# Attention slots of a fused block: the first pass of the next Q moved ahead of the value products

## The chip, the cores and the metric

One core of one Trainium2 chip. The time is the device time of one execution in microseconds. The kernel before was timed three times: 749.01 us median, 747.11 to 750.24.

## What is computed

The input x is 8 sequences of 512 tokens with 512 features. A context of 8 x 120 rows feeds a cross attention, and a gated feed-forward layer with ternary weights and 8 bit activations follows:

```python
q = heads(layernorm(x) @ Wq + bq) / sqrt(32)        # 16 heads of 32
k = heads(ctx @ Wk + bk); v = heads(ctx @ Wv + bv)
scores = where(mask == 0, -1e20, q @ k.T)           # 512 x 120 for each head
x = x + (softmax(scores) @ v) @ Wo + bo
w_q = clip(round(w * s), -1, 1) / s                 # s = 1 / mean(abs(w)) of gate, up and down
a_q = round(a * 127 / amax_row) / (127 / amax_row)
x = x + bitlinear(silu(bitlinear(h, w_gate)) * bitlinear(h, w_up), w_down)   # h = layernorm(x), inner 2048
```

## The kernel before

Every engine has its own instruction list, written out by hand; engines wait for each other on semaphores only, and each runs its list in order. The attention is cut into 32 slots, s = 0 to 31. Slot s is four heads (one group of 128 features) of one sequence: batch s // 4, group s % 4. After the slots the feed-forward layer runs tile by tile (32 tiles of 128 tokens) to the end. The change touches the slots alone.

Products that need more than the precision of one pass are split into a high and a low part: a projection of Q is three passes of four matmuls (`wq_hi*xn_hi`, `wq_lo*xn_hi`, `wq_hi*xn_lo`, `project_q`, L697), the output projection likewise (`project_o`, L764), the scores three passes of four and a fourth with the mask (`head_scores`, L712 and L716). ScalarE writes the high part when it empties a PSUM bank, VectorE the low part.

A slot on TensorE, in order: the scores of slot s in four banks SC; the transpose of an x tile (`turn_x`, L664, bank PJ); from slot 5 on the output projection of an earlier tile (bank OX); the transpose of the partial maxima (`turn_max`, L726, bank DEN); the value products and the denominators of slot s-1 (`value_product`, L744 into PV and L748 into DEN); the first pass of Q of slot s+1 (PJ); the matmuls that take the maxima out of the scores (`take_max`, L733, into SC); the other two passes of Q; K and V of slot s+2 (`project_kv`, L674 and L677). In slots 0 to 4 there is no output projection; Q of slot s+1 is done whole, in OX, right after the scores, and K and V go to PJ.

Three kinds of matmul tiling alternate here. The projections and the transposes use the whole array (128*128), scores and `take_max` four row tiles (32*128), value products and denominators four column tiles (120*32).

VectorE in a slot: 16 x 4 maxima of the scores (`maxima`, four at L1153), the low part of x^T (`split_x`, L1125), the maxima's high and low part (`split_max`, L1161 to L1169), in slots from 5 the first residual sum (L1193), the division of slot s-1 by its denominators (`attention_out`, L1176 to L1186, four operations), the statistics of the layer norm of x tile s+7 (`norm1`, L1111), the low part of Q (L1130), the low part of K and the bias of V (L1136, L1145).

ScalarE: high part of x^T (L925), high part of Q (L939), four exponentials (L960), high part of the attention output (L953), in slots 1 to 4 a quarter of the high part of Wo (`high_wo`, L944), high part of K (L932). In slots 0 to 5 it also sums the absolute values of four chunks of the feed-forward weights (`sum_abs`, L917): three before the exponentials, the fourth at the slot's end. From slot 8 on it turns one weight chunk a slot into ternary form.

GpSimd: the maxima spread over 512 columns (`spread_max`, L566), the low part of Wo in slots 1 to 4 (L548), from slot 4 the bias of the residual (L544), the low part of the attention output (`low_att`, L556), the normalising of x tile s+7 (`rstd1_of` and `norm1_apply`, L529 to L536). Tiles 4, 5 and 6 are normalised before slot 0.

SyncE issues all loads and stores, slot by slot; the chunks of weights for `sum_abs` go through four buffers, so the load of chunk n waits for the sum of chunk n-4. Wo is loaded in slot 0 behind the x load that waits for the transpose of tile 4.

In slot 7 TensorE adds the sums over partitions (L791, bank PJ, after the scores) and waits until VectorE has read them (L1272).

## Time and profile before

| | us |
|---|---|
| median of three runs | 749.01 |
| lowest, highest | 747.11, 750.24 |
| the profiled execution | 747.75 |
| its span in the trace | 746.0 |
| PE busy | 724.4 (97%) |
| DVE busy | 571.2 (77%) |
| ACT busy | 488.9 (66%) |
| POOL busy | 300.5 (40%) |
| start of the scores of slots 0, 1, 2, 3, 4, 5, 6, 7, 8 | 20.49, 31.19, 40.54, 51.37, 61.69, 72.01, 85.61, 97.44, 112.28 |
| start of the scores of slots 12, 13 | 159.59, 171.41 |
| start of the scores of slot 31 | 384.16 |

PE is TensorE, DVE VectorE, ACT ScalarE, POOL GpSimd, SP SyncE. The times are from the start of the span. A row of a timeline joins neighbouring instructions of one kind: its second number runs from the start of the first to the end of the last, and the matmuls' ends overlap the next row, so the length of a group is read as the distance to the start of the next one.

### The profile page before, as it was taken

The numbers are of one execution on the slowest core, as the hardware profiler recorded it, in microseconds if no ns is written. First come the engines' busy times: TensorE is split into PE (matmuls) and PEld (weight loads), VectorE is DVE, ScalarE is ACT, GpSimd is POOL, SyncE is SP. The second block draws the span as 40 slices with busy tenths as digits, with TensorE's granted clock in tenths as the row PEclk, the third lists the DMA queues.
The fourth block names the chain that finished last, engine by engine and source line by source line (L and its number), as shares of the span: only waits on it lengthen the run. The fifth ranks groups of instructions, "written<-read, shape, count | busy, mean of one in ns | idle before, by whom it ended". The sixth has DMA issues, their size and how long they took to land.

```text
span 746.0 us, 13496 instructions
## 1 busy us (share of the span) xinstructions
PE 724.4 (97%) x4182; PEld 416.1 (56%) x4182; DVE 571.2 (77%) x1235; ACT 488.9 (66%) x680; POOL 300.5 (40%) x340
## 2 busy tenths in 40 slices
PE   8898989999999999999999999999999999999997
PEld 7565666767676676766655444444444444444443
DVE  6687767787777778766776688888888888888874
ACT  3688435556555555655554678888788777887873
POOL 4555736555454655532665122333223332233300
PEclk9999999999999999999999999999999999999999
DMA  9967342534444353437277356555565555555552
GB/s 313 367 217 283 112 133 95 170 119 149 134 134 155 115 170 103 137 113 270 100 242 251 99 114 155 150 139 127 128 154 147 138 126 130 152 145 142 128 99 81
DMA packets 126790, 116.32 MB, mean 156 GB/s; under 512 B 87967, under 2 KB 88991, under 8 KB 126743
## 3 DMA queue, kind: packets, MB, share of 16 engines
q1 hardware_dynamic: 126455, 115.72, 52.5%
q8 instruction: 26, 0.43, 0.2%
q14 instruction: 21, 0.17, 0.1%
q10 hardware_dynamic: 288, 0.00, 0.0%
HBM read 72.18 MB, written 23.07 MB: 128 GB/s over the span
## 4 chain that ended last, share of the span: by engine, by line
PE 81%; POOL 5%; ACT 4%; issue 4%; DVE 4%; DMA 3%; SPq 0%; POOLq 0%; DVEq 0%; ACTq 0%
PE bank L859 13%; PE bank L764 12%; PE bank L843 12%; PE bank L845 12%; PE bank L697 11%; PE bank L744 4%; PE bank L712 3%; PE bank L748 3%; PE bank L674 3%; PE bank L677 3%; DMA w_abs<-in_w_all 3%; PE bank L664 2%; PE bank L733 2%; ACT hid L1049 1%; ACT gate L1042 1%
## 5 line engine op out<-in xcount | busy, mean ns | idle before, releaser
L843 PE MATMUL bank<-w_tern,xq_b 128*128 128x512 bf16 x512 | 194.0, 379 | 3.3 <-DVE hid L1316 2.2
L845 PE MATMUL bank<-w_tern,xq_b 128*128 128x512 bf16 x512 | 194.0, 379 | 0.0
L960 ACT ACTIVATE probs<-bank 128x512 f32<-128x512 f32 x128 | 66.1, 603 | 108.5 <-PE bank L733 108.4
L859 PE MATMUL bank<-w_tern,hid_t 128*128 128x512 bf16 x512 | 129.8, 379 | 0.0
L1042 ACT ACTIVATE gate<-bank,s_gu 128x512 f32<-128x512 f32 x128 | 86.5, 677 | 54.1 <-PE bank L845 53.7
L1316 DVE TENSOR_TENSOR hid<-bank,gate 128x512 f32<-128x512 f32 x128 | 88.1, 688 | 37.6 <-ACT gate L1042 35.1
L572 POOL TENSOR_TENSOR ve<-mv,consts 128x1 f32<-128x1 f32 x32 | 6.1, 191 | 214.8 <-DVE mv L1202 214.8
L1319 DVE TENSOR_REDUCE hmax<-hid 128x1 f32<-128x512 f32 x128 | 87.8, 686 | 4.4
L843 PEld LDWEIGHTS bank<-w_tern,xq_b 128*128 128x128 bf16 x512 | 50.0, 98 | 69.8 <-issue 12.3
L1049 ACT ACTIVATE hid<-hid,consts,hq 128x1024 f32<-128x1024 f32 x62 | 76.6, 1235 | 13.7 <-DVE hq L1333 13.7
L1153 DVE TRANSPOSE_TENSOR_REDUCE part<-bank 128x16 f32<-128x512 f32 x128 | 80.2, 684 | 6.5 <-PE bank L716 6.5
L859 PEld LDWEIGHTS bank<-w_tern,hid_t 128*128 128x128 bf16 x512 | 50.1, 98 | 60.2
L845 PEld LDWEIGHTS bank<-w_tern,xq_b 128*128 128x128 bf16 x512 | 50.1, 98 | 57.0
L556 POOL TENSOR_TENSOR att_lo<-rden,att_hi 128x512 fp32r<-128x512 f32 x32 | 41.3, 1291 | 83.2 <-ACT att_hi L953 83.2
L1057 ACT ACTIVATE hid_q<-hid,consts 128x1024 bf16<-128x1024 f32 x62 | 71.2, 1148 | 2.5
L580 POOL TENSOR_SCALAR z<-xl,mv,rstd 128x512 f32<-128x512 f32 x32 | 66.6, 2082 | 0.1
L536 POOL TENSOR_SCALAR x_in<-x_in,mv,rstd 128x512 f32<-128x512 f32 x28 | 58.3, 2082 | 2.9
L566 POOL TENSOR_TENSOR spread<-mm,near 128x512 fp32r<-128x512 f32 x32 | 33.5, 1048 | 64.4 <-DVE mm L1169 64.4
L925 ACT ACTIVATE xn_hi<-bank 128x512 fp32r<-128x512 f32 x32 | 19.2, 600 | 38.5 <-PE bank L664 38.5
L1130 DVE SCALAR_TENSOR_TENSOR q_lo<-bank,bq_sb,q_hi 128x512 fp32r<-128x512 f32 x32 | 24.0, 749 | 25.9 <-ACT q_hi L939 25.8
L544 POOL TENSOR_TENSOR x_res<-x_res,bo_sb 128x512 f32<-128x512 f32 x32 | 40.9, 1284 | 0.0
L697 PE MATMUL bank<-xn_hi,wq_hi 128*128 128x512 f32 x128 | 38.9, 426 | 0.3 <-ACT xn_hi L925 0.3
(112 smaller groups left out, 1282.3 us busy)
## 6 DMA issues: line engine op xcount, KB each, us to landing
w_abs<-in_w_all SPq DMA_DIRECT2D x24, 512.0 KB, 5.9
w_raw<-in_w_all SPq DMA_DIRECT2D x24, 512.0 KB, 5.2
x_in<-in_x SPq DMA_DIRECT2D x32, 256.0 KB, 3.2
x_res<-in_x SPq DMA_DIRECT2D x32, 256.0 KB, 3.2
x_d<-x SPq DMA_DIRECT2D x32, 256.0 KB, 2.1
xl<-x_d SPq DMA_DIRECT2D x32, 256.0 KB, 2.7
x_b<-x_d SPq DMA_DIRECT2D x32, 256.0 KB, 3.1
out_y<-y_out SPq DMA_DIRECT2D x32, 256.0 KB, 2.0
```

Source lines behind the costliest of these rows:

```text
L580: nc.gpsimd.tensor_scalar(z[:, two, :], xl[:, four, :], mv2[:, four, 0:1], rstd2[:, four:four + 1], ALU.subtract, ALU.mult).then_inc(z_out, 1)
L697: mm_ = nc.tensor.matmul(where[:], w_part[:, m, c, :], x_part[b % 2][:, c, :], start=(k == 0 and c == 0), stop=(k == 2 and c == KC - 1))
L764: mm_ = nc.tensor.matmul(where[:], a_part[:, b % 2, m, j * P:(j + 1) * P], w_part[:, m, :], start=(k == 0), stop=(k == len(O_PARTS) - 1))
L843: nc.tensor.matmul(gates[:], xq_b[:, four, c, :], w_tern[:, unit_place(u), c, :], start=(c == 0), stop=(c == KC - 1))
L845: mm_ = nc.tensor.matmul(ups[:], xq_b[:, four, c, :], w_tern[:, unit_place(FU + u), c, :], start=(c == 0), stop=(c == KC - 1))
L859: mm_ = nc.tensor.matmul(YB[two][:], hid_t[:, four, quarter * KC + c, :], w_tern[:, unit_place(2 * FU + quarter), c, :], start=(quarter == ...
L1042: nc.scalar.activation(gate[:, u % 2, :], (where or GB[u % 2])[:], ACT.Silu, scale=s_gu[:, four, 0:1])\
L1049: nc.scalar.activation(hid[:, two, cols], hid[:, two, cols], ACT.Identity, scale=hq[:, two:two + 1], bias=consts[:, 5:6]).then_inc(hid_rou ...
L1057: nc.scalar.activation(hid_q[:, two, cols], hid[:, two, cols], ACT.Identity, bias=consts[:, 2:3]).then_inc(hid_cast, 1)
L1153: nc.vector.tensor_reduce(part[:, hl, 0, :], SC[hl][:].rearrange("p (j r) -> p j r", r=32), AX_X, ALU.max, apply_transpose=True).then_inc( ...
L1316: nc.vector.tensor_tensor(hid[:, two, cols], (where or UB[u % 2])[:], gate[:, u % 2, :], ALU.mult)\
L1319: nc.vector.tensor_reduce(hmax4[:, two, u:u + 1], hid[:, two, cols], AX_X, ALU.max, apply_absolute_value=True).then_inc(hid_max, 1)
```

## The change

- In slots 5 to 30 the first pass of the next Q stands right behind `turn_max`, and `take_max` right behind the denominators.
- The setup no longer transposes x tile 4 and normalises only tiles 4 and 5. Slot 0 does Q of slot 1, tile 4, the maxima's transpose, and K and V of slot 2 (bank PV) ahead of `take_max`. Slot 1 transposes tiles 5 and 6.
- GpSimd normalises tile s+6 in slots 0 to 5, right behind the maxima; from slot 5 on tile s+7 at the slot's end, as before. VectorE's statistics follow, and from slot 5 they stand behind the low part of Q.
- ScalarE does the sums of chunks 0 to 2 and 4 to 6 behind the exponentials of slots 0 and 1, the quarters of Wo in slots 0 to 3, and in slots 1 to 4 the high part of K right behind the exponentials.
- The sum over partitions moves from the scores of slot 7 to behind the last Q pass of slot 7, into DEN; VectorE reads it after the statistics there, and `turn_max` of slot 8 waits for that.

```diff
--- before.py
+++ after.py
@@ -608,7 +608,7 @@
             nc.gpsimd.tensor_scalar(bq_sb[:], bq_sb[:], DH ** -0.5, 0.0, ALU.mult, ALU.add).then_inc(setup_pool, 1)
             rstd1_of(2)
             rstd1_of(3)
-            for n in (4, 5, 6):
+            for n in (4, 5):
                 rstd1_of(n)
                 norm1_apply(n)
@@ -616,6 +616,9 @@
                 spread_max(s)
                 if 1 <= s < 5:
                     low_wo(s - 1)
+                if s <= 5:
+                    rstd1_of(s + 6)
+                    norm1_apply(s + 6)
                 if 4 <= s < 31:
                     residual(s - 4)
                 if s == 30:
@@ -629,7 +632,7 @@
                     norm2_apply(s - 28, s % 2)
                 if s > 0:
                     low_att(s - 1)
-                if s + 7 < NS:
+                if 5 <= s < NS - 7:
                     rstd1_of(s + 7)
                     norm1_apply(s + 7)
@@ -723,6 +726,8 @@
                     pe.wait_ge(den_step, (s - 2) * 4 + 1)
                 elif s == 0:
                     pe.wait_ge(q_lo_out, 1)
+                if s == 8:
+                    pe.wait_ge(w_step, 1)
                 nc.tensor.transpose(DEN[:, 0:P], part[:].rearrange("p h r j -> p (h r j)"), ident[:])\
                     .then_inc(max_turned, 1)
@@ -779,53 +784,75 @@
             project_q(0, DEN)
             project_kv(0, OX)
             project_kv(1, PV)
-            turn_x(4, PJ)
             pe.wait_ge(setup_pool, POOL_SETUP)
             pe.wait_ge(mask_out, 1)
             pe.wait_ge(pick_out, 1)
+            def first_slot():
+                head_scores(0)
+                pe.wait_ge(v_out, 1)
+                project_q(1, OX)
+                turn_x(4, PJ)
+                turn_max(0)
+                pe.wait_ge(v_out, 2)
+                project_kv(2, PV)
+                take_max(0)
+            def early_slot(s):
+                head_scores(s)
+                if s == 1:
+                    pe.wait_ge(v_out, 3)
+                    turn_x(5, PV)
+                    pe.wait_ge(xn_lo_out, 5)
+                pe.wait_ge(q_lo_out, s + 1)
+                project_q(s + 1, OX)
+                pe.wait_ge(v_out, s + 2)
+                turn_x(s + 5, PJ)
+                turn_max(s)
+                if s == 1:
+                    pe.wait_ge(xn_lo_out, 6)
+                value_product(s - 1)
+                take_max(s)
+                pe.wait_ge(xn_lo_out, s + 6)
+                project_kv(s + 2, PJ)
             def slot(s):
+                t = s - 5 if s < 31 else 27
                 head_scores(s)
-                if s == 7:
-                    pe.wait_ge(w_abs_out, CHUNKS)
-                    nc.tensor.matmul(PJ[:, 0:CHUNKS], ones[:], w_sums[:], start=True, stop=True).then_inc(w_sum, 1)
-                    pe.wait_ge(w_step, 1)
-                if s < 5:
-                    pe.wait_ge(v_out, s + 1)
-                    project_q(s + 1, OX)
                 if s + 5 < NS:
-                    if s == 0:
-                        pe.wait_ge(xn_lo_out, 5)
-                    elif s <= 5:
+                    if s == 5:
                         pe.wait_ge(v_out, s + 2)
                     turn_x(s + 5, PJ)
-                if s >= 5:
-                    pe.wait_ge(v_out, min(s + 2, NS))
-                    if s == 31:
-                        pe.wait_ge(x1_out, 27)
-                    project_o(s - 5 if s < 31 else 27, OX)
+                pe.wait_ge(v_out, min(s + 2, NS))
+                if s == 31:
+                    pe.wait_ge(x1_out, 27)
+                project_o(t, OX)
                 turn_max(s)
-                if s > 0:
-                    value_product(s - 1)
-                if s < 5:
-                    take_max(s)
                 if s + 5 < NS:
                     pe.wait_ge(xn_lo_out, s + 6)
-                if 5 <= s < NS - 1:
+                if s < NS - 1:
                     project_q(s + 1, PJ, 0, 1)
-                if s >= 5:
-                    take_max(s)
-                if 5 <= s < NS - 1:
+                value_product(s - 1)
+                take_max(s)
+                if s < NS - 1:
                     project_q(s + 1, PJ, 1, 3)
+                if s == 7:
+                    pe.wait_ge(w_abs_out, CHUNKS)
+                    pe.wait_ge(den_step, (s - 1) * 4 + 1)
+                    nc.tensor.matmul(DEN[:, 0:CHUNKS], ones[:], w_sums[:], start=True, stop=True).then_inc(w_sum, 1)
                 if s + 2 < NS:
-                    if s >= 5:
-                        pe.wait_ge(x1_out, s - 4)
-                    project_kv(s + 2, OX if s >= 5 else PJ)
+                    pe.wait_ge(x1_out, s - 4)
+                    project_kv(s + 2, OX)
                 if s == 30:
                     pe.wait_ge(x1_out, 26)
                     project_o(26, OX)
-            for s in range(NS):
+            first_slot()
+            for s in range(1, 5):
+                early_slot(s)
+            for s in range(5, NS):
                 slot(s)
             def gate_up(t, u, four, pair=None):
@@ -1001,32 +1028,42 @@
             projected_q(0, DEN)
             projected_k(0, OX)
             projected_k(1, PV)
-            turned_x(4, PJ)
             high_wq(2)
             high_wq(3)
             def slot(s):
                 if s >= 5 and s + 5 < NS:
                     turned_x(s + 5, PJ)
-                if 4 * s < CHUNKS:
+                if s == 0:
+                    projected_q(1, OX)
+                    turned_x(4, PJ)
+                    projected_k(2, PV)
+                if s == 1:
+                    turned_x(5, PV)
+                if 2 <= s < CHUNKS // 4:
                     sum_abs(4 * s)
                     sum_abs(4 * s + 1)
-                if s < 5:
+                if 1 <= s < 5:
                     projected_q(s + 1, OX)
                     turned_x(s + 5, PJ)
-                if 4 * s < CHUNKS:
+                if 2 <= s < CHUNKS // 4:
                     sum_abs(4 * s + 2)
                 if 0 <= s - 8 < CHUNKS:
                     ternary(s - 8)
                 exponentials(s)
                 if 5 <= s < NS - 1:
                     projected_q(s + 1, PJ)
+                if 1 <= s < 5:
+                    projected_k(s + 2, PJ)
                 if s > 0:
                     high_att(s - 1)
-                if 1 <= s < 5:
-                    high_wo(s - 1)
-                if s + 2 < NS:
-                    projected_k(s + 2, OX if s >= 5 else PJ)
+                if s < 2:
+                    for n in range(4 * s, 4 * s + 3):
+                        sum_abs(n)
+                if s < 4:
+                    high_wo(s)
+                if 5 <= s < NS - 2:
+                    projected_k(s + 2, OX)
                 if s >= 29:
                     rounded(Lin(s - 29), s - 29, (s - 29) % 2)
                     cast_xq(Lin(s - 29), s - 29, (s - 29) % 2)
@@ -1259,52 +1296,67 @@
             norm1(5)
             split_k(1, PV)
             value_bias(1, PV)
-            split_x(4, PJ)
-            norm1(6)
+            def first_slot():
+                maxima(0)
+                split_max(0)
+                split_q(1, OX)
+                split_x(4, PJ)
+                split_k(2, PV)
+                value_bias(2, PV)
+                norm1(6)
+                low_wq(2)
+                low_wq(3)
+            def sum_weights():
+                dve.wait_ge(w_sum, 1)
+                nc.vector.tensor_reduce(w_mean[:], DEN[:, 0:CHUNKS].rearrange("p (w n) -> p w n", w=3),
+                                        AX_X, ALU.add).then_inc(w_step, 1)
...
             def slot(s):
                 if s == 31:
                     first_sum(26, OX)
                 maxima(s)
...
+                if s == 1:
+                    split_x(5, PV)
                 if s >= 5 and s + 5 < NS:
                     split_x(s + 5, PJ)
                 split_max(s)
                 if s < 5:
                     split_x(s + 5, PJ)
                     split_q(s + 1, OX)
-                if s == 0:
-                    low_wq(2)
-                    low_wq(3)
+                if s == 5:
+                    norm1(11)
                 if s >= 5:
                     first_sum(s - 5 if s < 31 else 27, OX)
-                if s > 0:
-                    attention_out(s - 1)
+                attention_out(s - 1)
                 if s >= 28:
                     norm2(Lin(s - 28), s - 28)
                     dve.wait_ge(ln2_step, (s - 28) * 2 + 1)
                     norm2_aggregate(s - 28)
                 if s >= 29:
                     step_of(Lin(s - 29), s - 29, (s - 29) % 2)
-                if s + 7 < NS:
-                    norm1(s + 7)
+                if s < 5:
+                    norm1(s + 6)
                 if 5 <= s < NS - 1:
                     split_q(s + 1, PJ)
+                if 5 <= s < NS - 7:
+                    norm1(s + 7)
+                if s == 7:
+                    sum_weights()
                 if s + 2 < NS:
                     where = OX if s >= 5 else PJ
                     split_k(s + 2, where)
                     value_bias(s + 2, where)
-            for s in range(NS):
+            first_slot()
+            for s in range(1, NS):
                 slot(s)
             def hidden(t, u, two, where=None):
```

## Rows read from the trace of the kernel before

**Rows 1.** The page's chain that ended last, share of the span by engine.

```profile
PE 81%; POOL 5%; ACT 4%; issue 4%; DVE 4%; DMA 3%; SPq 0%; POOLq 0%; DVEq 0%; ACTq 0%
```

**Rows 2.** Stretches: start:end, length, busy time of each engine (x instructions), clock, DMA, GB/s.

```profile
18.00:21.00 3.00, 1.14 (x13) 0.89 (x16) 1.57 (x6) 0.77 (x2) 2.82 (x4) 1.00 1.06 395
21.00:31.20 10.20, 8.18 (x52) 6.24 (x48) 7.76 (x16) 7.62 (x15) 5.70 (x5) 0.83 1.04 400
...
61.70:72.00 10.30, 9.33 (x70) 6.10 (x69) 8.18 (x19) 8.54 (x18) 6.38 (x6) 1.00 0.70 245
72.00:85.60 13.60, 12.59 (x82) 8.14 (x81) 9.49 (x20) 9.52 (x19) 9.18 (x9) 1.00 0.52 182
97.40:112.30 14.90, 12.29 (x89) 8.32 (x87) 9.60 (x22) 4.20 (x8) 6.43 (x7) 1.00 0.32 103
112.30:124.10 11.80, 11.80 (x82) 7.98 (x81) 9.07 (x19) 6.48 (x10) 6.35 (x7) 1.00 0.35 103
```

**Rows 3.** Waits of PE from 18 to 113 us: total us, times, longest us.

```profile
PE bank L733 <- POOL spread L566: 5.1, 5, 2.0
PE bank L664 <- DVE w_mean L1272: 2.6, 1, 2.6
...
PE bank L664 <- DVE v_sb L1145: 0.7, 1, 0.7
...
PE bank L764 <- POOL att_lo L556: 0.3, 1, 0.3
```

**Rows 4.** PE in slot 12, by time: start us, us, engine, line, operation, tiles.

```profile
159.59 0.51 PE L712 MATMUL bank<-q_hi,k_hi 32*128 32x512 f32 x4
...
164.02 0.27 PE L726 MATMUL bank<-ident,part 128*128 128x128 f32 x1
164.22 1.06 PE L744 MATMUL bank<-probs,v_sb 120*32 120x512 f32 x8
165.10 1.04 PE L748 MATMUL bank<-probs,ones 120*32 120x512 f32 x8
166.08 1.19 PE L697 MATMUL bank<-xn_hi,wq_hi 128*128 128x512 f32 x4
167.19 0.51 PE L733 MATMUL bank<-spread,pick 32*128 32x512 f32 x4
...
171.41 0.51 PE L712 MATMUL bank<-q_hi,k_hi 32*128 32x512 f32 x4
```

**Rows 5.** DVE in slot 12, by time.

```profile
163.51 0.68 DVE L1125 TENSOR_TENSOR xn_lo<-bank,xn_hi 128x512 fp32r<-128x512 f32 x1
...
170.48 0.75 DVE L1130 SCALAR_TENSOR_TENSOR q_lo<-bank,bq_sb,q_hi 128x512 fp32r<-128x512 f32 x1 [0.98 <-ACT q_hi L939]
```

**Rows 6.** PE in slots 0 and 4, by time, with the idle time before it.

```profile
19.90 0.66 PE L664 MATMUL bank<-ident,x_in 128*128 128x128 f32 x4 [1.86 <-POOL x_in L536]
...
21.63 2.07 PE L697 MATMUL bank<-xn_hi,wq_hi 128*128 128x512 f32 x4
...
63.06 1.19 PE L697 MATMUL bank<-xn_hi,wq_hi 128*128 128x512 f32 x4
```

**Rows 7.** ACT in slots 0 and 1, by time.

```profile
29.33 2.06 ACT L960 ACTIVATE probs<-bank 128x512 f32<-128x512 f32 x4
...
31.55 1.05 ACT L917 ACTIVATE w_abs<-w_abs 128x1024 f32<-128x1024 f32 x1
```

**Rows 8.** The load of wo: its issue, and its time from issue to landing.

```profile
L430 SPq DMA_DIRECT2D wo_sb<-in_wo x1: 434/434/434, 21.4 to 21.4; - x1
...
DMA to landing us min/median/max: 11.1/11.1/11.1
```

**Rows 9.** DVE in slot 4, first and last of four operations of the division.

```profile
68.81 0.70 DVE L1176 TRANSPOSE_TENSOR_REDUCE rden<-bank 128x16 f32<-128x512 f32 x1
...
70.58 0.69 DVE L1186 TENSOR_TENSOR rden<-bank,rden 128x512 f32<-128x512 f32 x1
```

**Rows 10.** POOL in slot 4, by time.

```profile
66.47 2.08 POOL L536 TENSOR_SCALAR x_in<-x_in,mv,rstd 128x512 f32<-128x512 f32 x1
```

29 lines of the change are left out of this document (13 added, 16 removed).

## The prediction

> **What bounds the kernel now.** The chain that ended last comes first: four fifths of it are matmuls [rows 1], so I look for stretches where PE isn't bound by its own work. The stretches by slot are next [rows 2]. In a steady slot (112.3 to 124.1) PE is busy all 11.80 us; a slot costs 11.83 us (171.41 - 159.59 = 11.82 [rows 4]), and 18 slots in a row show no idle time before any matmul. Three stretches are worse: slots 2 to 4 (10.3 us, of which 9.33 busy; slot 1, with almost no stall, took 9.35 by the table of starts), slot 5 (13.6 us) and slot 7 (14.9 us), both of which do the work of an 11.83 us slot. The waits of PE name the causes [rows 3]: `take_max` waits 5.1 us in all for GpSimd's spread maxima, 2.0 of it in slot 0; slot 7 waits 2.6 us for VectorE to read the weight sums; slot 5 waits 0.7 for V's bias and 0.3 for `att_lo`. Behind slot 31 nothing is changed. So the change can reach slot 7, the early slots and a few tenths in each steady slot, and I price these three.
>
> The sum is made against the profiled execution, 747.75 us (span 746.0). The median of the runs shown, 749.01, is 1.26 above it, and the predicted time is that median plus the sum.
>
> **Slot 7.** The scores of slot 8 started 14.84 us after those of slot 7; a slot without the stall takes 11.83, so 3.01 us are there. The two small matmuls stay: some 0.2 us. VectorE's three small operations (0.6 us together, an estimate: `w_mean` is read, scaled and inverted on a few columns, and such small operations of VectorE take about 0.2 us each; bounds 0.4 and 0.8) now lie before the low part of K and V's bias, which the output projection of slot 8 waits for. That had some 0.2 us to spare, the first Q pass has none (below), so up to 0.5 comes back. Nothing else waits: DEN's reader of slot 6 is long done, and the new wait of `turn_max(8)` ends 3 us before its turn. Term: -3.0 + 0.2 + 0.5 = **-2.3 us** (bounds -2.8 and -1.8).
>
> **The steady slots, 5 to 30.** Seen from `turn_max` in slot 12 [rows 4]: `turn_max` 0.20, value products 0.88, denominators 0.98, first Q pass 1.11, `take_max` 0.44, together 3.61 us. The chain behind `take_max` (exponentials, q_hi, q_lo, next scores) is the same as before: q_lo ends at 171.23 [rows 5] and the scores start at 171.41 [rows 4], so both PE's 4.2 us of work and this chain end within 0.1 us of each other, and what counts is when `take_max` starts.
> A group next to a change of tiling is longer: 0.98 against 0.88 for the same streaming, 1.11 against about 0.91 for a later Q pass that touches none. Before there are four such changes (full to column, back, full to row, back), after there are three (full to column, column to row, back to full). Column to row stands nowhere in the trace; the nearest rows bound it between nothing and the 0.4 us of both sides of `take_max` together. I take 0.2, the size of the others, so one change of the smallest kind, some 0.1 to 0.2 us, is saved.
> Against it stands a new wait. The first Q pass needs the low part of x^T and its bank PJ emptied by VectorE, which does that behind the maxima: it ends at 163.51 + 0.68 = 164.19 [rows 5]. Before, the pass started at 166.08 and had 1.9 us to spare; now its turn is at 164.02 + 0.1 to 0.2 [rows 4], so it waits about 0.1 us. The spread maxima, ready at 166.3, are then wanted at about 167.1, so they keep 0.8 to spare. The division starts 1 us later (at 167.2), takes 2.5 and ends 0.8 us before q_lo's turn. The statistics, moved behind q_lo, take 0.9 us and end 0.7 after the next scores start; K's low part and V's bias then end just as the maxima begin (1.3 us after that start): cover nearly used up, a tenth of delay at most, bounds 0 and +0.2 us a slot.
> Net: -0.15 + 0.07 = -0.08 us a slot, times 26 slots = **-2.1 us**. Bounds: -0.2 a slot (-5.2) and +0.2 (+5.2).
>
> The Trainium skill, TensorEngine Tiling (Array Packing), Key Properties, says that a change of tiling mode drains TensorE, and that a change of tile alone doesn't. By it each of the removed changes is a full one: 0.2 us by rows 4, 26 times, and the steady term would be -5.2 us instead of -2.1. The rows agree that there is a cost; whether column to row has it too no row here shows.
>
> **Slots 0 to 5, on the trace's own clock.** Slot 0: PE sat idle 1.86 us before tile 4's transpose [rows 6]; without it the scores of slot 0 start at about 18.3 instead of 20.49. Q of slot 1 ran at less than full clock: granted 0.83 in 21 to 31.2, after 18 to 21 with PE busy 1.14 of 3.00 us [rows 2]; its first pass took 1.87 us to the next group against 1.03 in slot 4 (21.63 and 63.06 [rows 6]). With the gap closed the clock should hold. The maxima's transpose comes at 22.9, the spread at 24.0 to 25.1, K and V of slot 2 beside it, `take_max` at 25.1 instead of 28.80. The exponentials (2.06 us [rows 7]) end at 27.7, and as the scores of slot 1 refill the same banks they end at 28.95, against 32.6: 3.7 us ahead.
> Slot 1 gives most of it back on ScalarE. Behind the exponentials come three sums (1.04 us apart [rows 7]), to 30.85; then the first quarter of Wo. Wo landed at 21.4 + 11.1 = 32.5 [rows 8] in a stretch where DMA ran at 1.04 of its share [rows 2]; its issue moves later with tile 4's transpose, but the queue ahead of it is the same, so again 32.5. Then Wo's quarter (0.55), the fourth sum (1.05) and x^T of tile 5 (0.6), to 34.8, its low part on VectorE to 35.5. The value products of slot 0 wait for just that. Spread to 37.4, `take_max` at 37.45 against 38.15: 0.7 ahead. PE idles 2.6 us before it.
> Slot 2: behind the exponentials (to 40.05) ScalarE has K's high part 0.35, `att_hi` 0.55, four sums and a quarter of Wo 4.7, and two sums more 2.1, to 47.9, before q_hi, then x^T to 49.1. K and V of slot 4 wait for its low part, to 49.85, where they could start at 47.4. The scores of slot 3 end at 53.2 against 52.8: 0.4 behind. The loads of chunks 8 to 11 wait for sums 4 to 7 and cover 0 to 0.9 us of further delay.
> Slots 3 and 4: GpSimd no longer has `low_att` ahead of the normalising, so the waits for the spread (three of the five in [rows 3]) shrink; by the same addition the scores of slot 5 end at 72.5 against 73.4: 0.9 ahead.
> Slot 5 loses again. Tile 10 was normalised two slots early; now its statistics follow the division in slot 4 (2.5 us, 68.81 to 71.27 [rows 9]; after the change to 71.5), then 0.9 of statistics, 0.8 of root and 2.08 of normalising [rows 10], to 75.4. Its transpose stands right behind the scores in slot 5, so PE waits 2.9 us there instead of 0.7. Behind the normalising are the residual and `low_att` (1.3 each), so the last third of the output projection starts at 77.95 against 77.16. The scores of slot 6 start 0.7 us later than before.
> That is +0.7 us. Besides, the 2.6 us gap in slot 1 is like the one before slot 0 that a lower clock followed, while the 2.0 us gap of slot 0 was followed by none. A fall costs 1.5 us (the two slowed passes) and would delay a chain with nothing to spare. At even chances I take half: **+1.5 us** (bounds -1 if Wo and the sums go 1.7 us faster than this addition, +5 if the clock falls in the gaps of slots 1, 2 and 5).
>
> **Sum.** -2.3 - 2.1 + 1.5 = -2.9 us: 744.85 for an execution like the profiled one, 749.01 - 2.9 = **746.1 us** predicted.
>
> **Rivals.**
> *B, faster: each slot saves a whole change of tiling.* -0.2 x 26 = -5.2, early slots +0.7, slot 7 -2.3: -6.8, 742.2 us. For it: the groups next to changes are 0.1 to 0.2 longer on either side [rows 4]. Against it: the wait for the low part of x^T.
> *C, slower: the first Q pass waits in every slot.* It now needs VectorE's result of the same slot with nothing to spare, where it had 1.9 us. If the wait, the restart after it and a column-to-row change of 0.4 make a slot 0.2 us longer, that is +5.2, with +1.5 and -2.3: +4.4, 753.4 us. It decides from 0.17 us a slot. For it: VectorE begins that low part only after the four maxima that `turn_max` waits for too, so the pass can't come earlier however PE is ordered. Against it: the two ends are 0.1 us apart at most by the rows.
> *D, no change in the steady slots.* Saving and wait cancel; +1.5 - 2.3 = -0.8, 748.2 us. For it: q_lo and PE both end within 0.1 us there, so PE's saving may only uncover the chain. That slot 7's gain doesn't appear isn't likely: its stall is named in one row and its cause is moved away.
>
> **How the numbers follow.** Half a per cent, 3.7 us, is about what a measurement of this kernel can tell from no change: 745.3 and 752.8 are the bounds. Forecast 0.37 (of it 0.09 below 745.3), B 0.31, D 0.19, C 0.13. Faster 0.40, same 0.28 + 0.19 = 0.47, slower 0.13. The range runs from 741.8, just below B, to 751.5, which leaves out most of C and the lower half of B's tail: about 2 in 10. The forecast's own range is 744 to 748.5.
>
> **What would show it.** In the trace after: slot 7 near 12 us with no wait for `w_mean`; steady slots of 11.7 to 11.8 us with a short wait of L697 for VectorE's `xn_lo` behind `turn_max`; scores of slot 1 ending near 29; idle PE of 2 to 3 us in slots 1, 2 and 5, released by `xn_lo` twice and by GpSimd's `x_in` once; the scores of slot 6 starting at 86 to 88. Wrong, if slots 2 to 4 are all under 10 us, if steady slots differ by more than 0.2 us, or if the clock falls outside these gaps.

## The result, and the profile after

The changed kernel took 751.37 us in the median of 11 runs (749.50 to 753.05), the kernel before 748.73 us beside it (746.21 to 750.24, 11 runs): ratio 1.0038, 95% interval 1.0021 to 1.0056. A second comparison (`e0_after`) gave 1.0031 (1.0015 to 1.0046). By the medians the change makes the kernel 2.6 us slower, where 2.9 us faster was forecast. The time lies inside the range given, at its slow end, and outside the forecast's own 744 to 748.5.

The profiled execution took 753.05 us and is the slowest of the eleven. The execution profiled before was 1.3 us faster than the median given above the prediction, so the two traces lie 5.3 us apart where the medians lie 2.6 apart. From the page of the changed kernel:

```profile
span 751.3 us, 13496 instructions
...
PE 728.4 (97%) x4182; PEld 418.7 (56%) x4182; DVE 571.5 (76%) x1235; ACT 488.7 (65%) x680; POOL 300.8 (40%) x340
...
PE 81%; DVE 6%; issue 4%; ACT 4%; POOL 2%; DMA 2%; SPq 1%; POOLq 0%; DVEq 0%; ACTq 0%
```

Against [rows 1] the share of POOL in the chain falls from 5 to 2%, that of DVE rises from 4 to 6%: the waits for the spread maxima went and waits for VectorE's `xn_lo` and `q_lo` came. The distances between the starts of the scores say where the time went:

| us | before | after | only the sum of weights moved (`e1_wsum`) | only the steady order (`e2_steady`) | only the early slots (`e3_early`) | the best (`e18_best`) |
|---|---|---|---|---|---|---|
| start of slot 0 | 20.49 | 19.97 | 21.38 | 21.92 | 18.18 | 19.85 |
| slot 0 | 10.70 | 7.99 | 13.69 | 10.70 | 8.03 | 11.66 |
| slot 1 | 9.35 | 14.20 | 9.13 | 9.32 | 14.18 | 9.12 |
| slot 2 | 10.83 | 14.45 | 10.32 | 10.33 | 14.31 | 9.32 |
| slot 3 | 10.32 | 9.47 | 10.33 | 10.32 | 9.39 | 9.32 |
| slot 4 | 10.32 | 10.06 | 10.32 | 10.32 | 10.06 | 9.33 |
| slot 5 | 13.60 | 16.15 | 13.60 | 13.40 | 16.36 | 13.86 |
| slot 7 | 14.84 | 12.09 | 12.05 | 17.44 | 16.11 | 12.04 |
| slot 12 | 11.82 | 11.87 | 11.83 | 11.87 | 11.82 | 11.83 |
| slot 27 | 11.52 | 11.34 | 11.51 | 11.34 | 11.54 | 11.54 |
| slot 29 | 11.54 | 12.84 | 11.51 | 12.83 | 11.51 | 11.54 |
| slot 31 to the end | 361.8 | 361.7 | 361.7 | 361.8 | 361.7 | 361.8 |

In the profiled execution the scores of slot 6 start 6.7 us later than before, slot 7 gives 2.75 back, the steady slots cost 0.04 each (0.7 in slots 8 to 26), slots 27 to 30 cost 0.8: together the 5.3 us by which the two spans differ. The start of slot 0 depends on when Wq's second quarter and x tile 4 land. Among kernels with the setup of before it lies between 19.79 and 21.92 us, among those with the new setup between 17.97 and 19.97: 2 us apart from one execution to the next, and about 2 us earlier with the new setup. Slot 0 itself took 7.99 to 8.03 us in all eight traces with the new early order, and 9.66 to 13.69 us in the ten with the old one.

PE's waits from 15 to 113 us in the changed kernel, in the form of [rows 3]:

```profile
PE bank L677 <- DVE xn_lo L1162: 2.8, 1, 2.8
PE bank L667 <- POOL x_in L536: 2.7, 1, 2.7
...
PE bank L738 <- POOL spread L566: 1.2, 5, 0.5
PE bank L731 <- DVE part L1194: 1.0, 2, 0.5
```

The spread's 5.1 us have become 1.2 and the 2.6 us of slot 7 are gone, both as forecast. In their place stand the two gaps that the forecast names, K and V of slot 4 waiting for x^T's low part, and tile 10's transpose waiting for GpSimd. What it had at even chances, the clock, is in the stretches, in the form of [rows 2]:

```profile
30.00:36.00 6.00, 6.00 (x26) 4.46 (x19) 2.70 (x5) 4.09 (x10) 2.00 (x1) 0.51 0.92 307
53.00:56.60 3.60, 3.52 (x16) 3.41 (x16) 3.50 (x7) 2.28 (x6) 0.00 (x0) 0.53 1.00 405
80.00:84.00 4.00, 3.75 (x12) 3.15 (x13) 2.05 (x3) 2.63 (x6) 2.58 (x3) 0.57 0.59 227
```

Three stretches near 0.5, the lower of the two levels, where the trace before has one (0.83 over 10.2 us [rows 2]). Two stand right behind the 2.8 and 2.7 us gaps. The first stands behind scores of slot 1 that were issued one head at a time, as the exponentials freed the banks. PE in slots 2 and 5, by time:

```profile
53.08 2.06 PE L677 MATMUL bank<-ctx_sb,wk_sb 128*128 128x120 f32 x8 [2.75 <-DVE xn_lo L1162]
54.93 1.75 PE L680 MATMUL bank<-wv_sb,ctx_sb 128*120 128x128 f32 x8
...
80.25 1.07 PE L667 MATMUL bank<-ident,x_in 128*128 128x128 f32 x4 [2.67 <-POOL x_in L536]
80.98 2.06 PE L769 MATMUL bank<-wo_hi,att_hi 128*128 128x512 f32 x4
82.83 1.49 PE L769 MATMUL bank<-wo_lo,att_hi 128*128 128x512 f32 x4
```

K and V took 3.5 us (53.08 to 56.61) instead of 1.95, the first pass of the output projection 1.85 instead of 1.0: in the two traces of the changed kernel a gap cost its length and 1.2 to 1.6 us behind it. `e15_wo_late` below shows a fall that lasted longer.

### The profile page after: what moved, and what is told of

It reads as the page before. It is cut to its first block, busy times and chain, and to the rows that moved or that the text cites. A ratio compares the mean times of both kernels' runs of the same rounds, so it can differ in the third digit from the quotient of the medians.

```text
span 751.3 us, 13496 instructions
## 1 busy us (share of the span) xinstructions
PE 728.4 (97%) x4182; PEld 418.7 (56%) x4182; DVE 571.5 (76%) x1235; ACT 488.7 (65%) x680; POOL 300.8 (40%) x340
## 4 chain that ended last, share of the span: by engine, by line
PE 81%; DVE 6%; issue 4%; ACT 4%; POOL 2%; DMA 2%; SPq 1%; POOLq 0%; DVEq 0%; ACTq 0%
PE bank L886 12%; PE bank L769 12%; PE bank L870 12%; PE bank L872 12%; PE bank L700 11%; PE bank L715 4%; PE bank L749 4%; PE bank L677 3%; PE bank L753 3%; PE bank L680 3%; PE bank L667 2%; PE bank L738 2%; DMA x_in<-in_x 1%; ACT hid L1086 1%; ACT gate L1079 1%
## 5 line engine op out<-in xcount | busy, mean ns | idle before, releaser
L536 POOL TENSOR_SCALAR x_in<-x_in,mv,rstd 128x512 f32<-128x512 f32 x28 | 58.3, 2081 | 2.9
L1213 DVE TRANSPOSE_TENSOR_REDUCE rden<-bank 128x16 f32<-128x512 f32 x32 | 22.9, 715 | 42.2 <-PE bank L753 42.2
L769 PE MATMUL bank<-wo_hi,att_hi 128*128 128x512 f32 x128 | 38.7, 424 | 1.6 <-ACT att_hi L980 1.6
```

The lines of the kernel that those rows point to most:

```text
L769: mm_ = nc.tensor.matmul(where[:], a_part[:, b % 2, m, j * P:(j + 1) * P], w_part[:, m, :], start=(k == 0), stop=(k == len(O_PARTS) - 1))
```

## The experiments

Sixteen runs beside the kernel before, fifteen of other kernels and one of the changed kernel again. Each result is a ratio to the kernel before with its 95% interval; 0.001 is 0.75 us. Edits are shown shortened.

### One part at a time

**`e1_wsum`**, before, with the sum of weights moved (VectorE reads it behind the low part of Q):

```diff
-(slot 7, behind the scores) matmul(PJ[:, 0:CHUNKS], ones, w_sums); pe.wait_ge(w_step, 1)
+(slot 7, behind Q's last pass) pe.wait_ge(den_step, (s - 1) * 4 + 1); matmul(DEN[:, 0:CHUNKS], ones, w_sums)
+(slot 8, turn_max) pe.wait_ge(w_step, 1)
```

> The kernel before with only the sum of weights moved: its matmul behind the last Q pass of slot 7, into DEN, read by VectorE behind the statistics. My theory (the loss of the whole change sits in slots 0 to 5): this part alone gains 2.7 us, slot 7 falls from 14.84 to about 12.1 us and slot 8 stays near 11.85. Rival (its delay comes back in slot 8, as VectorE's three small operations now lie ahead of V's bias): gain under 1.5 us, slot 8 above 12.5.

Measured 0.9933 (0.9909 to 0.9957), -5.0 us. Slot 7 fell by 2.79 us and slot 8 stayed at 11.84: the rival is out. The median fell by more than the trace's 2.8 us; the runs on the clock below show why. The clock also fell in slot 0 here, and slot 0 took 13.69 us. It fell a second time behind the wait of 2.0 us for the spread maxima, which every kernel with the old early order has:

```profile
31.08 0.59 PE L735 MATMUL bank<-spread,pick 32*128 32x512 f32 x4 [2.01 <-POOL spread L566]
31.59 2.06 PE L674 MATMUL bank<-ctx_sb,wk_sb 128*128 128x120 f32 x8
33.45 1.69 PE L677 MATMUL bank<-wv_sb,ctx_sb 128*120 128x128 f32 x8
```

Six of the ten traces with the old early order show a lower clock right behind this wait (`e1_wsum`, `e10_warm7`, `e11_nolock`, `e13_warm7b`, `e14_reduce`, `e18_best`). The trace before does not.

**`e2_steady`**, before, with the steady order (VectorE's statistics move behind the low part of Q as well):

```diff
                 turn_max(s)
+                pe.wait_ge(xn_lo_out, s + 6); project_q(s + 1, PJ, 0, 1)
                 value_product(s - 1)
-                pe.wait_ge(xn_lo_out, s + 6); project_q(s + 1, PJ, 0, 1)
                 take_max(s)
```

> The kernel before with only the steady order: in slots 5 to 30 the first Q pass behind turn_max, take_max behind the denominators, statistics behind q_lo. Theory, from the two traces: one change of tiling saved, 0.19 us, and a wait for xn_lo of about 0.2 us added, so 11.86 to 11.87 us a slot against 11.83 (+0.8 us over 20 slots); slots 27 and 28, which have no x tile to wait for, 11.34 against 11.52 (-0.4 us); slot 29 about 1.3 us longer, as the later division, the second layer norm and q_lo follow each other on VectorE. In all +1 to +2 us. Rival (the steady order is neutral or a gain, and slot 29's loss came from the early slots): -1 to +0.5 us.

Measured 1.0007 (0.9989 to 1.0024), by slots as expected: 11.87, 11.34, and 12.83 in slot 29, in all +1.3 us in slots 5 to 30 without slot 7. The rival on the slots is refuted; on the total the interval decides nothing. And slot 7, which this kernel has as before the change, took 17.44 us:

```profile
99.30 0.40 PE L791 MATMUL bank<-w_sums,ones 128*128 128x24 f32 x2
102.31 1.12 PE L664 MATMUL bank<-ident,x_in 128*128 128x128 f32 x4 [2.61 <-DVE w_mean L1277]
103.08 2.06 PE L764 MATMUL bank<-wo_hi,att_hi 128*128 128x512 f32 x4
104.93 1.91 PE L764 MATMUL bank<-wo_lo,att_hi 128*128 128x512 f32 x4
106.64 1.91 PE L764 MATMUL bank<-wo_hi,att_lo 128*128 128x512 f32 x4
```

The wait is the 2.6 us of [rows 3]; behind it the three passes run at half speed, 2.6 us more. So the kernel before has this gap too, and whether the clock falls behind it changes from one execution to the next.

**`e3_early`**, the changed kernel without the other two parts.

> The changed kernel with the steady order and the sum of weights as before the change, so only slots 0 to 5 differ from the kernel before. Theory (ScalarE's sums and Wo's quarter behind the exponentials, tile 10 normalised late, and the clock falling after the two gaps): the scores of slot 6 start 4 to 6 us later than before, idle gaps of about 2.7 us in slots 2 and 5, the total +4 to +6 us. Rival (much of the 6.7 us in the profile was the later landing of Wq and x tile 4 in that one execution, 1.6 us, and chance in the clock): +1 to +3 us.

Measured 1.0067 (1.0046 to 1.0088), +5.0 us. The theory holds: the start of slot 6 is 4.9 us later though slot 0 began 2.3 us earlier.

**`e0_after`**, the changed kernel again.

> The changed kernel once more, beside the others on one chip. If the parts add up as the three single edits were measured (sum of weights -5.0, steady order +0.5, early slots +5.0), it is +0.5 us against before; by the first comparison it is +2.8 us. Theory of the clock: the gaps are the same in each execution, the falls of the clock behind them are not, so a result between the two.

Measured 1.0031 (1.0015 to 1.0046), +2.3 us. Here only two stretches of low clock were in the trace, slot 1 took 12.89 us, and the start of slot 6 was 3.65 us later than before.

**`e17_no_early`**, the first two parts together.

> The kernel before with the sum of weights and the steady order of the change, slots 0 to 5 in the old order. If the parts add up: -4.4 (mean of the three runs that hold the moved sum) + 0.5 = -3.9 us, ratio 0.995, and the early part is 6 to 7 us, as changed kernel minus this one. Rival (the steady order costs more without the early part): ratio above 0.997.

Measured 0.9967 (0.9953 to 0.9980), -2.5 us. The 0.995 of the first guess lies just outside the interval and the rival's 0.997 inside it, so the rival is neither shown nor out. The early part, as changed kernel minus this one, is 4.8 us by `e0_after`: less than the 6 to 7 expected, and in agreement with `e3_early`. The parts -5.0, +0.5 and +5.0 add up to +0.5 where the whole is +2.3 to +2.8: within what the intervals allow, and the sum of weights is better put at 3 to 5 us (3.0 is `e2_steady` minus this run).

### The clock

**`e10_warm7` and `e13_warm7b`**: the kernel before, with useless matmuls in slot 7's stall.

```diff
                     nc.tensor.matmul(PJ[:, 0:CHUNKS], ones[:], w_sums[:], ...).then_inc(w_sum, 1)
+                    pe.wait_ge(v_out, 9)
+                    for _ in range(22):          # 11 in e13_warm7b
+                        nc.tensor.matmul(OX[:, 0:P], ident[:], ident[:], start=True, stop=True)
                     pe.wait_ge(w_step, 1)
```

> The kernel before with 22 matmuls of the identity (128x128, result unused, bank OX) put into slot 7's stall of 2.6 us, between the sum over partitions and the wait for VectorE. They add no wait and shorten none. Theory (in a part of the executions the clock falls behind that idle stretch and the output projection runs at half speed, 2.6 us in one trace): the median falls by 1 to 2 us though the slot itself stays at 14.8 us. Rival (the sum of weights moved gains 5.0 instead of 2.7 us by chance of measurement): no change, and slot 7 stays at 14.84.

Measured 1.0013 (0.9999 to 1.0028), but it was a poor test: 22 of them took 4.99 us, not under 2.6, and slot 7 took 16.99. The next run has half as many.

> The kernel before with 11 matmuls of the identity in slot 7's stall; in the trace of the first try each took 0.22 us, so 22 of them made the slot 2.15 us longer, and 11 take 2.4 us and fit into the 2.6 us. Theory (the clock falls behind that stall in a part of the executions): slot 7 stays at 14.84, its clock never falls, and the median is 0.7 to 1.7 us lower than before. Rival (the falls there are rare or cost nothing): within 0.3 us of before.

Measured 0.9980 (0.9965 to 0.9994), -1.5 us, with slot 7 at 14.83. Eleven matmuls whose result nobody reads make the kernel faster. This is the share of the stall that the trace before doesn't show.

The mean granted clock of every execution says the same. It was 0.995 or less in 73 of the 104 executions of the kernel before that ran beside the experiments, in 8 of 24 with the stall filled (these two kernels), and in 11 of 49 of the six kernels that have neither the stall nor the new early order.

**`e7_warm5b`**: the changed kernel, with 11 of them in slot 5 ahead of tile 10's transpose.

> The changed kernel with 11 matmuls of the identity (0.22 us each, bank OX, unused) in slot 5's gap of 2.7 us before tile 10's transpose. Theory (the clock falls behind that gap and slows two of the three passes of the output projection): slot 5 falls from 16.15 to about 14.9 us with the gap as long as before, 1 to 1.3 us faster than the changed kernel (ratio to before about 1.0015). Rival (att_lo, 1.8 us late in the run with tile 10 moved, sets the third pass anyway, so a faster clock only lengthens that wait): slot 5 at 15.9 to 16.3 us, no gain.

Measured 1.0007 (0.9993 to 1.0021) against 1.0031 and 1.0038, 1.8 to 2.3 us faster. Slot 5 took 14.79 instead of 16.15:

```profile
76.35 2.72 PE L827 MATMUL bank<-ident 128*128 128x128 f32 x22
79.01 0.66 PE L667 MATMUL bank<-ident,x_in 128*128 128x128 f32 x4
79.42 1.18 PE L769 MATMUL bank<-wo_hi,att_hi 128*128 128x512 f32 x4
80.44 1.10 PE L769 MATMUL bank<-wo_lo,att_hi 128*128 128x512 f32 x4
```

Tile 10 comes 2.66 us behind the scores as before the filling, but the passes take 1.0 us each. The rival (`att_lo` sets the third pass) is refuted for this order.

### The early slots, wait by wait

**`e5_act_old`**: the changed kernel with ScalarE's old order from slot 1 on.

```diff
-                if 2 <= s < CHUNKS // 4:     # sums 4s, 4s+1 and 4s+2 ahead of the exponentials
+                if 1 <= s < CHUNKS // 4:
-                if s < 2:                    # sums 4s to 4s+2 behind the exponentials
+                if s < 1:
-                if s < 4: high_wo(s)
+                if 1 <= s < 5: high_wo(s - 1)
```

> The changed kernel with ScalarE's order of slot 1 as before the change: sums 4, 5 and 6 ahead of Q's and x's high parts and the exponentials, and the quarters of Wo in slots 1 to 4, so that nothing in slot 0 waits for the load of Wo; the sums of slot 0 stay behind its exponentials. Theory (ScalarE's queue behind the exponentials of slots 0 and 1 makes slots 1 and 2 14.2 and 14.4 us long): slot 2 falls to 10 to 11.5 us and loses its 2.75 us gap before K and V, slot 1 becomes 12 to 14 us, since its sums now lie ahead of q_hi; 2 to 4 us faster than the changed kernel. Rival (the clock's falls or the later tile preparation make those slots long): slots 1 and 2 together stay within 1 us of 28.6.

Measured 1.0072 (1.0046 to 1.0097), slower than the changed kernel by 2.6 to 3.1 us, and both guesses fail. Slot 2 fell to 11.22 us as the theory has it, but slots 3, 4 and 5 rose to 11.15, 11.15 and 17.70: PE waited 9.5 us in four waits for GpSimd's `x_in`. The quarters of Wo now come late, and on GpSimd their low part stands ahead of the normalising, whose tile is wanted in the very next slot: four times GpSimd waits 4.0 to 4.1 us for `wo_hi`. With this order on GpSimd the later normalising needs the earlier quarters of Wo.

**`e15_wo_late`**: only Wo's first quarter moves, from slot 0 to ahead of the exponentials of slot 1.

> The changed kernel with the first quarter of Wo on ScalarE in slot 1, behind the high part of x tile 6, instead of in slot 0, where it waits for the load. Theory (that wait, 1.9 us in the trace, holds the fourth sum, x tile 5's high part, and with it the value products of slot 0): slot 1 falls from 12.9 to 14.2 by 1 to 2 us where the clock holds, ScalarE no longer waits for Wo, total 0.7 to 2 us faster than the changed kernel. Rival (Q of slot 2, slowed by the clock behind the paced scores, sets the value products): slot 1 stays at 14.2, no gain.

Measured 1.0017 (1.0002 to 1.0031), 1.1 to 1.6 us less than the changed kernel's two results, but the intervals overlap, so the gain in the total isn't shown. Slot 1 took 11.27 us against 12.89 in `e0_after`, both without a fall of the clock in it, so on slot 1 the theory holds. This trace gave the gain back: behind slot 2's gap, 2.62 us here, the clock stayed low from 49.0 to 58.3 us, through K and V, the scores and two passes of Q.

```profile
54.72 2.08 PE L700 MATMUL bank<-xn_hi,wq_hi 128*128 128x512 f32 x4
56.60 1.91 PE L700 MATMUL bank<-xn_hi,wq_lo 128*128 128x512 f32 x4
```

Slot 3 took 11.66 us instead of 9.4 to 9.9, and 11.76 in `e7_warm5b`, where the clock did the same. Such a fall costs nearly 4 us behind the gap: 1.7 in K and V, and 2.2 in slot 3 against the 9.47 of the changed kernel.

The two rows of ScalarE in the changed kernel that it and the next rest on, the wait for Wo's load, and the wait for chunk 9, in front of q_hi of slot 3:

```profile
34.29 0.63 ACT L971 ACTIVATE wo_hi<-wo_sb 128x512 fp32r<-128x512 f32 x1 [1.91 <-DMA wo_sb<-in_wo]
...
50.09 1.06 ACT L944 ACTIVATE w_abs<-w_abs 128x1024 f32<-128x1024 f32 x1 [1.09 <-DMA w_abs<-in_w_all]
51.05 0.19 ACT L944 ACTIVATION_READ_ACCUMULATOR w_abs<-w_abs 128x1 f32 x1
51.14 0.67 ACT L966 ACTIVATE q_hi<-bank,bq_sb 128x512 fp32r<-128x512 f32 x1
```

**`e6_x10`**: tile 10's transpose between the second and the third pass of the output projection in slot 5.

```diff
+                if s == 5:
+                    project_o(t, OX, 0, 2 * G); turn_x(s + 5, PJ); project_o(t, OX, 2 * G)
```

> The changed kernel with tile 10 transposed in slot 5 between the second and the third pass of the output projection instead of right behind the scores. Theory (slot 5 is 16.15 instead of 13.60 us because PE waits 2.7 us for GpSimd's normalising of tile 10 with nothing else to do, and the clock falls behind that gap): slot 5 falls to 14 to 14.6 us, the gap to under 1 us, the clock doesn't fall there, total 1.5 to 2 us faster than the changed kernel. Rival (the third pass waits for att_lo, which GpSimd does behind the same normalising, so the gap only moves): slot 5 stays above 15.3 us.

Measured 1.0022 (1.0008 to 1.0035). Slot 5 stayed at 16.33: the gap moved to the third pass, 1.8 us for `att_lo`, and the clock fell there all the same. The rival is right.

**`e16_repaired`**: the last two together, with sums 4 and 5 ahead of the exponentials of slot 1, and the steady order of before.

> The changed kernel with the steady order of before; Wo's first quarter and the sums 4 and 5 on ScalarE ahead of the exponentials of slot 1; tile 10 transposed between the second and the third pass in slot 5. Theory (the early slots' loss is ScalarE's queue in slots 1 and 2 and GpSimd's in slot 5): slots 1 and 2 together 23 to 24.5 us instead of 26.6 to 28.6; slot 5 unchanged near 16; 2 to 3 us faster than the changed kernel. Rival (each wait removed uncovers the next, as in the last two runs): 0 to 1.5 us faster, ratio to before 1.001 or more.

Measured 0.9947 (0.9927 to 0.9968). Slots 1 and 2 took 24.16 us together and slot 5 16.61, as the theory has them. It is 6 to 7 us faster than the changed kernel, more than the 2 to 3 expected. Its trace has 3.6 us less than the changed kernel's first one in slots 0 to 5 and 1.5 us less behind slot 7, the cost of the steady order, which the expectation didn't count. The rest is open. Still it isn't faster than the sum of weights alone.

### The waits for the spread maxima without the new early order

**`e8_pool`**: before, with the sum of weights moved, and GpSimd's normalising behind the spread in slots 1 to 3.

```diff
                 spread_max(s)
+                if 1 <= s < 4:
+                    rstd1_of(s + 7); norm1_apply(s + 7)
                 if 1 <= s < 5:
                     low_wo(s - 1)
...
-                if s + 7 < NS:
+                if s + 7 < NS and not 1 <= s < 4:
                     rstd1_of(s + 7); norm1_apply(s + 7)
```

> The kernel before with the sum of weights moved and, in slots 1 to 3, GpSimd's normalising of tile s+7 right behind the spread maxima, ahead of the low part of Wo and low_att. Theory (the waits of 0.97 us for the spread in slots 2, 3 and 4 come from GpSimd doing the normalising last): these three waits go, slots 2 to 4 take about 9.5 us instead of 10.8, 10.3 and 10.3, and with the 2.7 us of slot 7 the gain is 5 to 5.7 us. Rival (ScalarE is next: Wo's quarter and four sums leave no room at 9.4 us a slot, so q_hi and the exponentials come later): slots of 10 us or more, gain 3 to 4 us.

Measured 0.9949 (0.9931 to 0.9966), slots 2 to 4 of 11.11, 10.39 and 10.38. The rival's figures came true, but nothing was gained over `e1_wsum`, and neither guess names the reason. The waits for the spread fell from 5.1 to 3.6 us, and in their place `turn_max` waits 2.6 us, in four waits, for VectorE's `part`. Two operations of VectorE have become longer. VectorE and GpSimd in slot 3 of this run:

```profile
54.90 0.77 DVE L1162 COPY part<-part 128x64 f32<-128x64 f32 x1
...
56.42 0.48 DVE L1169 CAST m_hi<-m_all 128x32 fp32r<-128x32 f32 x1
```

```profile
54.34 1.29 POOL L548 TENSOR_TENSOR wo_lo<-wo_sb,wo_hi 128x512 fp32r<-128x512 f32 x1
55.57 1.30 POOL L556 TENSOR_TENSOR att_lo<-rden,att_hi 128x512 fp32r<-128x512 f32 x1
```

In a steady slot the same two take 0.20 and 0.18 us. Here they end at 55.67 and 56.90, and GpSimd's operations at 55.63 and 56.87.

**`e11_nolock` and `e14_reduce`** write the two copies in other ways, on top of `e8_pool`:

```diff
(the copy within part likewise)
-                nc.vector.tensor_copy(m_hi[:], m_all[:])
+                nc.vector.tensor_tensor(m_hi[:], m_all[:], m_all[:], ALU.max)              # e11_nolock
+                nc.vector.tensor_reduce(m_hi[:], m_all[:].unsqueeze(2), AX_X, ALU.max)     # e14_reduce
```

> The kernel before with the sum of weights moved, GpSimd's normalising ahead in slots 1 to 3, and VectorE's two small copies (the doubled maxima, the high part of the maxima) written as a maximum of the tile with itself, the same values. In the run without that last edit the copies took 0.77 and 0.48 us instead of 0.20 and 0.18, each ending with a GpSimd operation that ran beside it. Theory (a VectorE copy inside SBUF can't run while GpSimd has an operation under way, a two-operand operation can): copies of 0.2 us, slots 2 to 4 of 9.4 to 9.9 us instead of 11.1, 10.4 and 10.4, 2 to 3 us faster than the run without. Rival (the copies just wait for the same semaphore as something else): they stay at 0.5 to 0.8 us and nothing is gained.

Measured 0.9940 (0.9920 to 0.9960): nothing measurable was gained, and the operations still took 0.79 and 0.46 us. The theory of this run is refuted.

> The kernel before with the sum of weights moved, GpSimd's normalising ahead in slots 1 to 3, and VectorE's two small copies as reductions over an axis of length one, which read one tensor; as two-operand maxima they still took 0.79 and 0.46 us and ended with GpSimd's operations. Theory (what waits for GpSimd is any VectorE operation that needs its second way into SBUF, a copy or two SBUF operands, and a reduction needs one): both take 0.2 us, slots 2 to 4 of 9.4 to 9.9 us, 1.5 to 2.8 us faster than the run with plain copies. Rival (every VectorE operation on SBUF alone waits there): unchanged at 0.5 to 0.8 us.

Measured 0.9932 (0.9912 to 0.9952), slots 2 to 4 of 10.10 us. VectorE in slot 3:

```profile
55.34 0.22 DVE L1162 TENSOR_REDUCE part<-part 128x64 f32<-128x64 f32 x1
...
56.30 0.19 DVE L1169 TENSOR_REDUCE m_hi<-m_all 128x32 fp32r<-128x32 f32 x1
56.52 0.81 DVE L1174 SCALAR_TENSOR_TENSOR mm<-m_all,is_low,m_hi 128x32 fp32r<-128x32 f32 x1
```

Both are short now, and the next one, which reads two tensors of SBUF, is the one that waits (0.25 us elsewhere), to 57.33; GpSimd's `att_lo` ran from 56.00 to 57.29 beside it. So the theory on what waits holds. The gain was 0.3 us in slots 3 and 4 and 1.0 in slot 2, and the total isn't clear of `e8_pool`'s.

**`e18_best`** takes GpSimd out of that moment, and puts K's high part first on ScalarE:

```diff
                 spread_max(s)
+                if 2 <= s < 5: low_wo(s - 2)
                 if 1 <= s < 4: rstd1_of(s + 7); norm1_apply(s + 7)
-                if 1 <= s < 5: low_wo(s - 1)
+                if s == 4: low_wo(3)
```

> The kernel before with the sum of weights moved; in slots 1 to 3 GpSimd's normalising behind the spread maxima, and the low parts of Wo's first three quarters one slot later, ahead of it; K's high part ahead of the attention's on ScalarE in slots 1 to 4; VectorE's two copies as reductions. Theory (the last wait in slots 2 to 4 is the maxima's low part, held 0.6 us by GpSimd's low parts, and K's high part): slots 2 to 4 of 9.3 to 9.6 us instead of 10.1, 1.5 to 2.3 us faster than the run without the last two edits: ratio 0.990 to 0.9925. Rival (ScalarE's sums fill those slots): 9.9 us or more, ratio 0.993.

Measured 0.9908 (0.9890 to 0.9926), -6.9 us: slots 1 to 4 of 9.12, 9.32, 9.32 and 9.33 us; the waits for the spread are down to 2.7 us in all, 2.0 of it in slot 0. The last operation on the maxima took 0.25 us again. Which of the two edits gave how much isn't shown. At 741.91 us in the median this is the fastest of all. Of the change it holds the moved sum of weights and K's high part right behind the exponentials, and of the normalising behind the spread only slots 1 to 3, with the tiles in the old order.

## Why the prediction was wrong

**Slot 7: right, and more than it said.** -2.3 us was forecast, -2.75 stands in the trace. Nothing came back in slot 8, 11.86 us against 11.83. Missing was the clock behind the stall, which by `e13_warm7b` is worth another 1.5 us (0.4 to 2.6) of the median.

**Steady slots: the saving about right, the wait too small, and one slot missed.** -2.1 us was forecast; by the slots of the trace it is +1.5 us (0.7 in slots 8 to 26, 0.8 in slots 27 to 30). PE in slot 12 after, as in [rows 4]:

```profile
168.07 0.27 PE L731 MATMUL bank<-ident,part 128*128 128x128 f32 x1
168.30 1.21 PE L700 MATMUL bank<-xn_hi,wq_hi 128*128 128x512 f32 x4
169.44 1.06 PE L749 MATMUL bank<-probs,v_sb 120*32 120x512 f32 x8
170.32 1.04 PE L753 MATMUL bank<-probs,ones 120*32 120x512 f32 x8
171.30 0.51 PE L738 MATMUL bank<-spread,pick 32*128 32x512 f32 x4
171.73 1.18 PE L700 MATMUL bank<-xn_hi,wq_lo 128*128 128x512 f32 x4
```

From `turn_max` to the second pass it is 3.66 us against 3.61. Slot 27 has no x tile and so no wait, and shows the order by itself:

```profile
345.70 0.33 PE L731 MATMUL bank<-ident,part 128*128 128x128 f32 x1
345.78 1.17 PE L700 MATMUL bank<-xn_hi,wq_hi 128*128 128x512 f32 x4
346.88 1.07 PE L749 MATMUL bank<-probs,v_sb 120*32 120x512 f32 x8
347.76 1.04 PE L753 MATMUL bank<-probs,ones 120*32 120x512 f32 x8
348.73 0.51 PE L738 MATMUL bank<-spread,pick 32*128 32x512 f32 x4
349.17 1.19 PE L700 MATMUL bank<-xn_hi,wq_lo 128*128 128x512 f32 x4
```

It is 3.47 us here, and the slot is 0.18 us shorter than before: one change of tiling less, where 0.15 was forecast. The drain that the Trainium skill names (TensorEngine Tiling (Array Packing), Key Properties) is there in full, column to row included (0.97 us for the denominators in front of `take_max`, 0.98 in front of a full pass in [rows 4], 0.88 for the value products, which have no change behind them). The failed term is the wait. The forecast let the first pass's turn come 0.1 to 0.2 us behind `turn_max`, and charged 0.07. Between a transpose and a full pass there is no change of tiling and the distance is 0.08 us (345.70 to 345.78); the wait makes it 0.23, and the pass 1.14 instead of 1.10. That is 0.19 us where 0.07 was charged. It takes all of the saving, and is rival C's mechanism without its size. The row that says so was at hand: x^T's low part ends at 164.19, 0.17 behind `turn_max` [rows 4, 5].
Slot 29 was not looked at. From slot 28 on VectorE has the second layer norm between the division and q_lo. The division, 1 us later, finds no room there any more. VectorE in slot 29, then PE's two waits that the slot before the change doesn't have:

```profile
372.24 0.72 DVE L1213 TRANSPOSE_TENSOR_REDUCE rden<-bank 128x16 f32<-128x512 f32 x1 [1.44 <-PE bank L753]
...
376.40 0.73 DVE L1167 SCALAR_TENSOR_TENSOR q_lo<-bank,bq_sb,q_hi 128x512 fp32r<-128x512 f32 x1
```

```profile
368.06 1.20 PE L769 MATMUL bank<-wo_hi,att_lo 128*128 128x512 f32 x4 [0.43 <-POOL att_lo L556]
...
377.19 0.50 PE L715 MATMUL bank<-q_hi,k_hi 32*128 32x512 f32 x4 [0.81 <-DVE q_lo L1167]
```

The slot is 1.3 us longer: 0.43 for `att_lo`, which GpSimd does behind the second layer norm, 0.81 for q_lo. The same two waits and the same 1.3 us stand in `e2_steady`. The forecast priced all 26 slots by slot 12.

**Slots 0 to 5: the queues right, the clock mis-sized.** +1.5 us was forecast, +5.0 measured (`e3_early`). The queues came as written: slot 1 held by Wo's load (where the clock held), slot 2 by six sums on ScalarE in front of q_hi, slot 5 by tile 10. The gap in slot 2 was put at 2.4 and was 2.3 to 2.8 us, the one in slot 5 at 2.9 and was 2.7. What failed is the step "at even chances I take half": half of one fall was charged, 0.75 us. All six traces in which slot 2 kept its gap (the changed kernel twice, `e3_early`, `e6_x10`, `e15_wo_late`, `e7_warm5b`, where it was 2.3 us) show a fall there. The five in which slot 5 wasn't filled show one in slot 5 too. `e5_act_old` and `e16_repaired`, whose slot 2 has no such gap, show none in it; `e7_warm5b` gets 1.8 to 2.3 us back from the one that it fills. The bound of +5 was the case to expect. The even chances rested on one trace, in which no fall followed the 2.0 us gap of slot 0; six of the ten traces with that gap have one.
In slot 1 the mechanism was another than the forecast's. It had a gap of 2.6 us before the value products and a fall behind it. In `e0_after` PE waits 1.9 us there and no fall follows. In the changed kernel's first trace, `e3_early` and `e6_x10` the clock falls earlier, at the scores of slot 1; the passes of Q then run at half rate and hide that wait, and the slot takes 14.2 us instead of 12.9. This is the forecast's own sign of being wrong, a fall outside the gaps that it names. That the exponentials' pace in front of those scores brings it on is argued, not shown.
Not seen at all: the copies of VectorE that wait for GpSimd. In slots 2 and 4 of the changed kernel `turn_max` waits 0.5 us for them. In slot 2 the copy ends at 47.42 us, with GpSimd's `att_lo`:

```profile
46.19 1.23 DVE L1194 COPY part<-part 128x64 f32<-128x64 f32 x1
```

This may be why slots 3 and 4 gained 0.7 to 1.2 us where the forecast had 1.3; no run separates it.

**Rivals.** D, no change in the steady slots, was right up to slot 26 but for 0.04 us a slot (saving and wait cancel), and missed slot 29. B, and the sum with -5.2 us beside it, had the saving right and left out the wait. The whole has C's sign, but by the clock in the early slots, which the forecast held only as a bound. That 751.37 still lies under the range's end of 751.5 is luck: of the three terms only slot 7's came near.

## What to carry to other kernels

Falls of the clock followed idle stretches of PE of 2.0 to 2.8 us here. Price such a stretch as its length and another 1 to 4 us behind it, know that one trace may show the fall or not, and look for such stretches among those that a change opens, not only those that it closes. A reordering that saves a fixed tenth per step has to be held against the slack of everything moved forward, and read also in the steps at the ends, where another engine's load is different. When small operations of VectorE take several times their usual length, look at what GpSimd had under way at their end.
